# Early-fusion block on one Trainium2 core: dividing six hidden chunks four to two between ScalarE and VectorE, and all outputs to VectorE

## The chip, the cores and the metric

The kernel runs on one core of one Trainium2 chip. A core has five engines with instruction streams of their own that meet only at semaphores: TensorE (PE in the profile; its weight loads are shown apart as PEld), VectorE (DVE), ScalarE (ACT), GpSimd (POOL) and SyncE (SP), which here only issues transfers. Matrices lie in SBUF, TensorE writes its products into the eight banks of PSUM, and VectorE and ScalarE read them there. The metric is the device time of one execution in microseconds. Before the change the median of three runs is 147.73 us (147.22 to 148.04).

## What is computed

The reference turns 32 images into 16 tokens each (five shifted copies, patches, a layer norm, one linear layer), adds 32 text tokens to each image, and sends the 48 tokens of width 192 through one attention layer and one quantised feed-forward layer, both with a residual:

```python
h = _L0_tok_ref(x, gamma, beta, W, b)
h = jnp.concatenate([h, txt], axis=1)
h = h + _L0_attn_ref(_layernorm(h, axis=-1), w_qkv, w_proj, b_proj, temperature)
h = h + _L0_ffn_ref(_layernorm(h, axis=-1), b2, W1, b1, W2, gelu_lut)

# _L0_ffn_ref
q = jnp.clip(jnp.round(hidden_states / S_FC_IN) + ZP_FC_IN, -128, 127).astype(jnp.int32)
acc1 = (q - ZP_FC_IN) @ W1.T + b1                       # 192 -> 768
g_in = jnp.clip(jnp.round(acc1.astype(jnp.float32) * M1) + ZP_G_IN, -128, 127).astype(jnp.int32)
g_out = gelu_lut[g_in + 128]
acc2 = (g_out - ZP_G_OUT) @ W2.T                        # 768 -> 192
y = acc2.astype(jnp.float32) * (S_G_OUT * W2_S) + b2
```

The table that stands for the GELU has 64 entries. Where it has a single step, as with these inputs, a hidden value is one of two numbers, and the layer between the two matrix products is a comparison with a threshold.

## The kernel before

The 1,536 rows (32 images of 48 tokens) lie as 12 tiles of 128 rows. The tokens' linear layer and the layer norm come first, then eight rounds of attention over four images each, then the part that the change is about: the output projection of attention, a second layer norm, and the feed-forward layer. This last part is worked in three groups (`gi` 0 to 2) of four tiles, 512 rows each.

For one group the work runs as follows. VectorE adds the projection to `h` (`residual`, L1075), takes the statistics, and makes the factors; ScalarE normalizes three of the four tiles to int8 (`ln2_norm`, L816), VectorE the fourth (L1101); VectorE casts all four to bf16 (`quantize`, L1109). TensorE transposes them (`turn_q`, L1436) and ScalarE copies the transposes out of PSUM (`qt_copy`, L823). Then TensorE multiplies by the first weights (`ffn_in`, L1454): the 768 hidden columns are six chunks `n` of 128, two matmuls each, and each chunk of each group is a job, numbered `6 * gi + n`. A job writes one of the five banks of `HID_BANKS`, job modulo 5, so that it waits for the chunk five jobs before it to be read out (`wait_steps`).

The reading out is the comparison with the threshold. `SIGN = (1, 3, 5)` names the chunks that ScalarE makes, as a Sign with a bias (`signs`, L833), which gives -1 or 1; VectorE makes chunks 0, 2 and 4 (`steps_of`, L1142) as a comparison less 0.5, which gives -0.5 or 0.5. The second weights `w2t` of ScalarE's chunks are therefore halved when they are copied. That copy happens once, early in the attention rounds: `turn_weights` transposes three chunks at a time into one of two banks, in the order of odd and even chunks, and `w_copy` (L712) copies three chunks and scales them by 1 or 0.5.

TensorE multiplies the hidden values by the second weights (`ffn_out`, L1467) in two halves of two tiles, 12 matmuls each, into two banks, and a half of one group waits until the half of the group before has been read from its bank. For groups 0 and 1, ScalarE scales the half out of PSUM into `yo` (`scale_out`, L840, semaphore `yo_scaled`), and GpSimd adds `h` to it (`add_residual`, L629, semaphore `y_ready`). For group 2, VectorE scales and adds in one instruction (`finish`, L1150, semaphore `y_last`). Beforehand GpSimd has added a constant row to each tile of `h` (`add_constant`, L622). SyncE stores the token rows when group 0 is done (L487, four transfers), and the text rows when all is done (L491, three transfers; GpSimd issues the fourth, L639).

The order on each engine is the order in which the code issues the work; nothing reorders it. TensorE's order of the end is: the projections, `turn_q(0)`, jobs 0 to 4, `turn_q(1)`, jobs 5 to 10, fillers (`keep_clock`, L1186, which multiply ones), job 11, the first half of `ffn_out(0)`, `turn_q(2)`, the second half, jobs 12 to 17, `ffn_out(1)`, `ffn_out(2)`. VectorE's is `steps_of(0)`, `quantize(2)`, `steps_of(1)`, `steps_of(2)`, `finish(2)`. For each chunk VectorE passes a branch (L1124) that would lead to the long path of a table with several steps, also for the chunks that ScalarE makes.

Of the kernel before, what the change touches and what calls it, by code (L numbers as in the profile page):

```python
# [6 lines left out]
ALU = mybir.AluOpType  # L7
ACT = mybir.ActivationFunctionType
# [44 lines left out]
EPS = 1e-5  # L53
F = 768
FC = F // P
SIGN = (1, 3, 5)
LUT = 64
GT = 4
NG = T // GT
# [75 lines left out]
def build(nc, x, txt, gamma, beta, w_tok, b_tok, w_qkv, w_proj, b_proj, temp, b2, w1, b1, w2, lut, out):  # L135
    with ExitStack() as ctx:
# [3 lines left out]
        def sem(name):  # L140
            return ctx.enter_context(nc.semaphore(name))
# [219 lines left out]
        g_dve = sem("g_dve")  # L361
        g_act = sem("g_act")
        f2_ps = sem("f2_ps")
        yo_scaled = sem("yo_scaled")
        y_ready = sem("y_ready")
        y_last = sem("y_last")
        out_done = sem("out_done")
        out_pool = sem("out_pool")

# [97 lines left out]
        def _(sp):  # L467
# [17 lines left out]
            sp.wait_ge(y_ready, 2)  # L485
            for q in range(4):
                sp.dma_start(out_tok[:, q], yo[q:P:4, 0:TT, :]).then_inc(out_done, 16)  # L487
            sp.wait_ge(y_ready, 4)
            sp.wait_ge(y_last, 2)
            for q in range(3):  # L490
                sp.dma_start(out_txt[:, q], yo[q:P:4, TT:T, :]).then_inc(out_done, 16)  # L491
            sp.wait_ge(out_done, 16 * 7)
# [4 lines left out]
        def _(pool):  # L497
# [124 lines left out]
                    gp.tensor_tensor(h[:, t], h[:, t], cb[:, :], ALU.add).then_inc(h2_bias, 1)  # L622
                pool.wait_ge(h2_bias, GT * (gi + 1))

            def add_residual(gi):
                for k in range(2):
                    pool.wait_ge(yo_scaled, 2 * gi + k + 1)
                    r = slice(GT * gi + 2 * k, GT * gi + 2 * k + 2)
                    gp.tensor_tensor(yo[:, r], yo[:, r], h[:, r], ALU.add).then_inc(y_ready, 1)  # L629

            add_constant(0)
            add_constant(1)
            add_constant(2)
            add_residual(0)
            add_residual(1)

            pool.wait_ge(y_last, 2)
            pool.wait_ge(y_ready, 4)
            pool.dma_start(out_txt[:, 3], yo[3:P:4, TT:T, :]).then_inc(out_pool, 16)  # L639
            pool.wait_ge(out_pool, 16)  # L640

# [2 lines left out]
        def _(act):  # L644
# [59 lines left out]
            def w_copy(u):  # L704

                act.wait_ge(wt_ps, u + 1)
                bank = WT_BANKS[u % 2]
                if u < 2:
                    a.copy(w1t[:, :, 3 * u:3 * u + 3, :].rearrange("p c n k -> p n c k"),
                           psb[0:EC, bank, 0:6 * P].rearrange("p (n c k) -> p n c k", n=3, c=C2)).then_inc(wt_ready, 1)  # L710
                else:
                    a.mul(w2t[:, u % 2:FC:2, :], psb[:, bank, 0:3 * E].rearrange("p (n e) -> p n e", n=3),  # L712
                          0.5 if u % 2 in SIGN else 1.0).then_inc(wt_ready, 1)

            def q_copy(i):

# [116 lines left out]
                        a.activation(g[:, gi % 2, n, :], ps[:, HID_BANKS[job % len(HID_BANKS)], :], ACT.Sign,  # L833
                                     bias=afast[:, n:n + 1]).then_inc(g_act, 1)

            def scale_out(gi):
                for k in range(2):
                    act.wait_ge(f2_ps, 2 * gi + k + 1)
                    r = slice(GT * gi + 2 * k, GT * gi + 2 * k + 2)
                    a.activation(yo[:, r], ps[:, OUT_BANKS[k], 0:2 * E].rearrange("p (t e) -> p t e", t=2), ACT.Copy,  # L840
                                 scale=sfin[:, 0:1]).then_inc(yo_scaled, 1)

            ln2_std(0)
            ln2_norm(0)
            qt_copy(0)
# [6 lines left out]
            signs(0, SIGN[2:])  # L852
            signs(1)
            qt_copy(2)
            scale_out(0)
            signs(2)
            scale_out(1)

        @block.vector  # L860
        def _(dve):
# [283 lines left out]
            def finish(gi):  # L1145
                dve.wait_ge(h2_bias, GT * (gi + 1))
                for k in range(2):
                    r = slice(GT * gi + 2 * k, GT * gi + 2 * k + 2)
                    dve.wait_ge(f2_ps, 2 * gi + k + 1)
                    v.scalar_tensor_tensor(yo[:, r], ps[:, OUT_BANKS[k], 0:2 * E].rearrange("p (t e) -> p t e", t=2),  # L1150
                                           sfin[:, 0:1], h[:, r], ALU.mult, ALU.add).then_inc(y_last, 1)

            residual(0)
            residual(1)
# [14 lines left out]
            normalize_last(2)  # L1169
            steps_of(0)  # L1170
            quantize(2)
            steps_of(1)
            steps_of(2)
            finish(2)

        @block.tensor
        def _(pe):
# [57 lines left out]
            def turn_weights(u):  # L1236

                if u >= 2:
                    pe.wait_ge(wt_ready, u - 1)
                bank = WT_BANKS[u % 2]  # L1240
                for k in range(3):
                    for c in range(C2):
                        if u < 2:
                            last = tr(psb[0:EC, bank, (2 * k + c) * P:(2 * k + c + 1) * P], w1b[:, 3 * u + k, c * EC:(c + 1) * EC], identb[:, :])
                        else:
                            last = tr(psb[:, bank, k * E + c * EC:k * E + (c + 1) * EC], w2b[:, c, 2 * k + u % 2:F:FC], identb[0:EC, 0:EC])
                last.then_inc(wt_ps, 1)

            def tokens(t):
# [208 lines left out]
            def ffn_out(gi, halves=(0, 1)):  # L1458
                pe.wait_ge(h2_ready, 4)
                pe.wait_ge(g_dve, (FC - len(SIGN)) * (gi + 1))  # L1460
                pe.wait_ge(g_act, len(SIGN) * (gi + 1))
                for k in halves:
                    if gi >= 1:
                        pe.wait_ge(yo_scaled, 2 * (gi - 1) + k + 1)
                    for t in range(2):
                        for n in range(FC):
                            last = mm(ps[:, OUT_BANKS[k], t * E:(t + 1) * E], g[:, gi % 2, n, (2 * k + t) * P:(2 * k + t + 1) * P],  # L1467
                                      w2t[:, n], start=(n == 0), stop=(n == FC - 1))
                    last.then_inc(f2_ps, 1)
# [44 lines left out]
```

## Time and profile before

| | |
|---|---|
| median of three runs | 147.73 us (147.22 to 148.04) |
| profiled execution, its own time | 147.07 us |
| its span | 145.30 us |
| TensorE busy | 134.3 us, 92% of the span |
| VectorE busy | 105.5 us, 73% |
| ScalarE busy | 82.2 us, 57% |
| GpSimd busy | 83.0 us, 57% |
| granted TensorE clock, mean | 0.996 of full speed |

The span is the time between the first and the last instruction of the profiled execution, and 1.77 us of its time lie around it. The shares are averages over stages that are limited by different engines. What the change touches lies in the last 20 us or so, and there the chain of waits and the timelines of single engines say more than the shares: a chain shows, back from the last instruction, who released whom; a timeline shows in brackets how long an engine stood idle before a group of instructions and who ended that.

### The profile page before, as it was taken

The numbers are of one execution on the slowest core, as the hardware profiler recorded it, in microseconds if no ns is written. First come the engines' busy times: TensorE is split into PE (matmuls) and PEld (weight loads), VectorE is DVE, ScalarE is ACT, GpSimd is POOL, SyncE is SP. The second block draws the span as 40 slices with busy tenths as digits, with TensorE's granted clock in tenths as the row PEclk, the third lists the DMA queues.
The fourth block names the chain that finished last, engine by engine and source line by source line (L and its number), as shares of the span: only waits on it lengthen the run. The fifth ranks groups of instructions, "written<-read, shape, count | busy, mean of one in ns | idle before, by whom it ended". The sixth has DMA issues, their size and how long they took to land.

```text
span 145.3 us, 4705 instructions
## 1 busy us (share of the span) xinstructions
PE 134.3 (92%) x1892; PEld 111.1 (76%) x1892; DVE 105.5 (73%) x275; ACT 82.2 (57%) x197; POOL 83.0 (57%) x109
## 2 busy tenths in 40 slices
PE   7989998999999979899999999998999999899960
PEld 5169755789968967788888888886889996667660
DVE  5719999997998388787878787878901899990630
ACT  0046496966863554656575747486875046866710
POOL 7991798977859166665757484848300000666561
PEclk9999999999999999999999999999999999999998
DMA  2999999920000000000000000000000000000025
GB/s 54 305 314 231 252 269 295 288 68 5 0 0 0 5 0 5 0 5 5 2 5 5 0 5 0 5 7 5 0 5 0 0 5 0 2 2 0 31 82 217
DMA packets 4936, 8.98 MB, mean 62 GB/s; under 512 B 1489, under 2 KB 2546, under 8 KB 4914
## 3 DMA queue, kind: packets, MB, share of 16 engines
q1 hardware_dynamic: 4050, 6.71, 16.8%
q10 hardware_dynamic: 816, 1.78, 4.5%
q8 instruction: 15, 0.25, 0.7%
q0 software_dynamic: 48, 0.20, 0.3%
q14 instruction: 7, 0.06, 0.1%
HBM read 7.50 MB, written 1.18 MB: 60 GB/s over the span
## 4 chain that ended last, share of the span: by engine, by line
PE 67%; DVE 18%; ACT 6%; issue 3%; POOL 3%; DVEq 0%; ACTq 0%; POOLq 0%
PE ps L1186 9%; PE ps L1296 7%; PE ps L1311 7%; PE ps L1348 7%; PE ps L1366 5%; PE ps L1251 4%; PE ps L1454 4%; PE ps L1292 4%; PE ps L1467 3%; PE ps L1196 3%; PE ps L1334 3%; DVE stats L1079 3%; DVE h L1075 2%; PE ps L1215 2%; PE ps L1224 2%
## 5 line engine op out<-in xcount | busy, mean ns | idle before, releaser
L602 POOL TENSOR_TENSOR xs_mem<-xs_mem,rs 128x576 f32<-128x576 f32 x15 | 17.0, 1152 | 12.8 <-DVE rs L1037 12.8
L595 POOL TENSOR_TENSOR wa_mem<-wa_mem,mx 128x576 f32<-128x576 f32 x15 | 17.3, 1152 | 10.3 <-DVE mx L1029 10.2
L751 ACT COPY wa_mem<-ps 128x192 f32<-128x192 f32 (+1 forms) x32 | 12.3, 403 | 15.4 <-PE ps L1348 14.9
L1186 PE MATMUL ps<-ones 128*128 128x128 f32 x126 | 19.5, 309 | 1.0 <-POOL ones L508 1.0
L1186 PEld LDWEIGHTS ps<-ones 128*128 128x128 f32 x126 | 17.9, 220 | 1.6 <-POOL ones L508 1.0
L622 POOL TENSOR_TENSOR h<-h,cb 128x192 f32<-128x192 f32 x12 | 6.7, 591 | 21.3 <-DVE qb L1109 21.3
L1035 DVE TENSOR_REDUCE rs<-xs_mem 128x12 f32<-128x576 f32 x16 | 11.6, 723 | 6.6 <-ACT xs_mem L741 6.6
L1022 DVE TENSOR_TENSOR wa_mem<-ps,dmask 128x576 f32<-128x576 f32 x16 | 12.0, 753 | 4.0 <-PE ps L1334 4.0
L1348 PE MATMUL ps<-ident,xs_mem 128*128 128x128 f32 x96 | 13.5, 277 | 0.6 <-POOL xs_mem L602 0.6
L1311 PE MATMUL ps<-wqkv,hnt_mem 96*64 96x96 f32 x256 | 12.3, 249 | 1.5 <-DVE wa_mem L1015 1.1
L1311 PEld LDWEIGHTS ps<-wqkv,hnt_mem 96*64 96x64 f32 x256 | 10.9, 137 | 2.2 <-issue 1.1
L1296 PE MATMUL ps<-hnt_mem,wqkv 96*128 96x192 f32 x64 | 12.5, 339 | 0.0
L1029 DVE TENSOR_REDUCE mx<-wa_mem 128x12 f32<-128x576 f32 x16 | 12.1, 753 | 0.6
L1251 PE MATMUL ps<-we,xt 108*128 108x192 f32 x72 | 12.2, 329 | 0.0
L1348 PEld LDWEIGHTS ps<-ident,xs_mem 128*128 128x128 f32 x96 | 10.8, 141 | 1.7 <-issue 0.8
L1251 PEld LDWEIGHTS ps<-we,xt 108*128 108x128 f32 x72 | 11.6, 190 | 0.5 <-issue 0.5
L741 ACT ACTIVATE xs_mem<-wa_mem 128x576 f32<-128x576 f32 x16 | 11.1, 709 | 0.5 <-POOL wa_mem L595 0.4
L1296 PEld LDWEIGHTS ps<-hnt_mem,wqkv 96*128 96x128 f32 x64 | 10.2, 189 | 0.9
L1142 DVE TENSOR_SCALAR xs_mem<-ps,tfast 128x512 bf16<-128x512 f32 x9 | 6.5, 743 | 4.4 <-PE ps L1454 4.2
L1454 PE MATMUL ps<-qt,w1t 96*128 96x512 bf16 x36 | 8.6, 379 | 0.7 <-DVE xs_mem L1142 0.6
L1366 PE MATMUL ps<-wa_mem,vb 128*32 128x48 f32 x384 | 8.7, 209 | 0.2
L1366 PEld LDWEIGHTS ps<-wa_mem,vb 128*32 128x32 f32 x384 | 6.5, 109 | 3.0 <-ACT wa_mem L751 1.9
(172 smaller groups left out, 281.4 us busy)
## 6 DMA issues: line engine op xcount, KB each, us to landing
wa_mem<-in_L_tok_W SPq DMA_DIRECT2D x14, 108.0 KB, 6.8
h<-in_txt SPq DMA_DIRECT2D x1, 768.0 KB, 8.1
wa_mem<-in_L_tok_W ACTq DMA_DIRECT2D x6, 108.0 KB, 7.9
w1i<-in_L_ffn_W SPq DMA_DIRECT2D x1, 576.0 KB, 8.1
w2i<-in_L_ffn_W SPq DMA_DIRECT2D x1, 576.0 KB, 7.7
out_h<-wa_mem SPq DMA_DIRECT2D x3, 192.0 KB, 2.5
wa_mem<-in_L_tok_W SPq DMA_DIRECT2D x7, 72.0 KB, 7.3
xs_mem<-in_x ACTq DMA_DIRECT2D x1, 432.0 KB, 5.8
```

Source lines behind the costliest of these rows:

```text
L595: gp.tensor_tensor(sm[:, buf], sm[:, buf], mx[:, buf].unsqueeze(2).broadcast_to([P, HEADS, NTOK]), ALU.subtract).then_inc(shifted, 1)
L602: gp.tensor_tensor(pr[:, i % 4, :, 0:NTOK], pr[:, i % 4, :, 0:NTOK], rs[:, buf].unsqueeze(2).broadcast_to([P, HEADS, NTOK]), ALU.mult).the ...
L751: a.copy(pt[:, buf, pairs], ps[:, bank, 0:count * P].rearrange("p (j m k) -> p j m k", j=count, m=2)[:, :, :, 0:NTOK]).then_inc(pt_ready, 1)
L1022: v.tensor_tensor(sm[:, buf].rearrange("p (j e) k -> p j (e k)", e=2), ps[:, B_S:B_S + 5, :].rearrange("p b k -> p (b k)")[:, FIRST_PIECE[ ...
L1029: v.tensor_reduce(mx[:, buf], sm[:, buf], AX.X, ALU.max).then_inc(max_ready, 1)
L1186: mm(ps[:, bank, 0:P], ones[:, :], ones[:, :], start=True, stop=True)
L1251: last = mm(ps[:, 4 + t, 0:E], xt[:, t, ch], we[:, ch], start=(ch == 0), stop=(ch == NCH - 1))
L1296: last = mm(ps[:, bank, 0:4 * NTOK], wqkv[:, c, at:at + P], images(c, i, 4), start=(c == 0), stop=(c == 1))
L1311: last = mm(ps[KPAD * eo:KPAD * eo + KPAD, B_QA + b, AT_V + m * EC:AT_V + (m + 1) * EC], hnt[:, c, image * KPAD:(image + 1) * KPAD], wqkv[ ...
L1348: last = tr(ps[:, B_PT + j // 4, (j % 4) * P:(j % 4) * P + P], pr[:, i % 4, slot_of(2 * j, buf):slot_of(2 * j, buf) + 2, :].rearrange("p e ...
L1366: last = mm(ps[32 * k:32 * k + 32, bank, at:at + NTOK], vb[:, i // 2 % 2, buf, m, j].rearrange("p e d -> p (e d)"), pt[:, buf, j, m], star ...
L1454: last = mm(ps[:, HID_BANKS[job % len(HID_BANKS)], :], w1t[:, c, n], qt[:, gi % 2, c, :], start=(c == 0), stop=(c == 1))
```

## The change

ScalarE now makes chunks 1, 2, 4 and 5, VectorE 0 and 3. The second weights are copied in two lots that fit this: chunks 0 and 3, then chunks 1, 2, 4 and 5. VectorE makes all outputs with the instruction that it used for group 2; `scale_out` and `add_residual` go, and all outputs count on `y_ready`, on which TensorE's next group, the stores and GpSimd's transfer wait. On VectorE group 0's outputs stand between chunk 0 and chunk 3 of group 1, and group 1's follow the chunks of group 2. The core of the diff:

```diff
-SIGN = (1, 3, 5)
+SIGN = (1, 2, 4, 5)
+
+LOTS = ((0, 1), (1, 3))
...
-            sp.wait_ge(y_ready, 4)
-            sp.wait_ge(y_last, 2)
+            sp.wait_ge(y_ready, 6)
...
-            def add_residual(gi):
-                for k in range(2):
-                    pool.wait_ge(yo_scaled, 2 * gi + k + 1)
-                    r = slice(GT * gi + 2 * k, GT * gi + 2 * k + 2)
-                    gp.tensor_tensor(yo[:, r], yo[:, r], h[:, r], ALU.add).then_inc(y_ready, 1)
-
             add_constant(0)
             add_constant(1)
             add_constant(2)
-            add_residual(0)
-            add_residual(1)
-
-            pool.wait_ge(y_last, 2)
-            pool.wait_ge(y_ready, 4)
+
+            pool.wait_ge(y_ready, 6)
             pool.dma_start(out_txt[:, 3], yo[3:P:4, TT:T, :]).then_inc(out_pool, 16)
...
-                    a.mul(w2t[:, u % 2:FC:2, :], psb[:, bank, 0:3 * E].rearrange("p (n e) -> p n e", n=3),
-                          0.5 if u % 2 in SIGN else 1.0).then_inc(wt_ready, 1)
+                    b0, b1 = LOTS[u - 2]
+                    a.mul(w2t[:, :, :].rearrange("p (a b) e -> p a b e", b=3)[:, :, b0:b1],
+                          psb[:, bank, 0:2 * (b1 - b0) * E].rearrange("p (a b e) -> p a b e", a=2, e=E),
+                          0.5 if b0 in SIGN else 1.0).then_inc(wt_ready, 1)
...
-            def scale_out(gi):
-                for k in range(2):
-                    act.wait_ge(f2_ps, 2 * gi + k + 1)
-                    r = slice(GT * gi + 2 * k, GT * gi + 2 * k + 2)
-                    a.activation(yo[:, r], ps[:, OUT_BANKS[k], 0:2 * E].rearrange("p (t e) -> p t e", t=2), ACT.Copy,
-                                 scale=sfin[:, 0:1]).then_inc(yo_scaled, 1)
-
...
             qt_copy(2)
-            scale_out(0)
             signs(2)
-            scale_out(1)
...
-                                           sfin[:, 0:1], h[:, r], ALU.mult, ALU.add).then_inc(y_last, 1)
+                                           sfin[:, 0:1], h[:, r], ALU.mult, ALU.add).then_inc(y_ready, 1)
...
             steps_of(0)
             quantize(2)
-            steps_of(1)
+            steps_of(1, (0,))
+            finish(0)
+            steps_of(1, range(1, FC))
             steps_of(2)
+            finish(1)
             finish(2)
...
                     if gi >= 1:
-                        pe.wait_ge(yo_scaled, 2 * (gi - 1) + k + 1)
+                        pe.wait_ge(y_ready, 2 * (gi - 1) + k + 1)
```

Two places of the order that this gives. On VectorE, the rows from the first chunk of group 1 on; the TENSOR_SCALAR that reads `ps` and `tfast` is that chunk, `g_dve` the count of VectorE's chunks, the COMPARE_AND_BRANCH the branch of the next chunk, and what follows it the long path that these inputs skip. Before:

```order
L1124 UNCONDITIONAL_BRANCH [waits g_dve]
L1142 TENSOR_SCALAR xs_mem<-ps,tfast 128x512
L1140 UNCONDITIONAL_BRANCH
L1124 COMPARE_AND_BRANCH
L1129 MEMSET wa_mem 128x512 [waits f1_ps]
```

and now:

```order
L1107 UNCONDITIONAL_BRANCH [waits g_dve]
L1125 TENSOR_SCALAR xs_mem<-ps,tfast 128x512
L1123 UNCONDITIONAL_BRANCH
L1133 SCALAR_TENSOR_TENSOR wa_mem<-ps,sfin,h 128x384 [waits f2_ps,h2_bias]
L1133 SCALAR_TENSOR_TENSOR wa_mem<-ps,sfin,h 128x384 [waits f2_ps]
L1107 COMPARE_AND_BRANCH
```

The two outputs of group 0, which wait for TensorE's last-layer matmuls (`f2_ps`), now stand between chunk 0 and the branches that lead to chunk 3. On TensorE, jobs 12, 13 and 14 (group 2, chunks 0 to 2), two matmuls each; `g_act` and `g_dve` count the chunks that ScalarE and VectorE have made. Before:

```order
L1454 MATMUL ps<-qt,w1t 128x512 [waits g_act,qt_ready]
L1454 MATMUL ps<-qt,w1t 128x512
L1454 MATMUL ps<-qt,w1t 128x512 [waits g_dve]
L1454 MATMUL ps<-qt,w1t 128x512
L1454 MATMUL ps<-qt,w1t 128x512 [waits g_act]
L1454 MATMUL ps<-qt,w1t 128x512
```

and now:

```order
L1441 MATMUL ps<-qt,w1t 128x512 [waits g_act,qt_ready]
L1441 MATMUL ps<-qt,w1t 128x512
L1441 MATMUL ps<-qt,w1t 128x512 [waits g_act]
L1441 MATMUL ps<-qt,w1t 128x512
L1441 MATMUL ps<-qt,w1t 128x512 [waits g_dve]
L1441 MATMUL ps<-qt,w1t 128x512
```

Job 13 changes its wait from VectorE to ScalarE, and job 14, whose bank was that of job 9 (group 1, chunk 3), from ScalarE to VectorE.

## Rows read from the trace of the kernel before

**Rows 1.** The page, part 1: busy us, share of the span, instructions of each engine.

```profile
PE 134.3 (92%) x1892; PEld 111.1 (76%) x1892; DVE 105.5 (73%) x275; ACT 82.2 (57%) x197; POOL 83.0 (57%) x109
```

**Rows 2.** Chain of waits in order of time, its end: start us, us, what.

```profile
125.40 0.18 issue
125.58 0.06 DVEq L1124
...
126.59 0.14 issue
...
132.73 1.02 ACT qt L823
...
136.55 3.98 PE ps L1467 x48
140.56 0.63 DVE wa_mem L1150
```

**Rows 3.** Timeline of TensorE: start us, us, instructions [idle before, releaser].

```profile
126.73 2.75 PE L1454 MATMUL ps<-qt,w1t 96*128 96x512 bf16 x12 [0.57 <-DVE xs_mem L1142]
...
132.53 1.15 PE L1467 MATMUL ps<-w2t,xs_mem 128*128 128x192 bf16 x12
```

**Rows 4.** Timeline from 135 us on, all engines, the rest of TensorE's running blocks.

```profile
134.66 1.89 PE L1454 MATMUL ps<-qt,w1t 96*128 96x512 bf16 x8
...
136.39 4.12 PE L1467 MATMUL ps<-w2t,xs_mem 128*128 128x192 bf16 x48
```

**Rows 5.** Timeline of VectorE.

```profile
121.93 0.38 DVE L1101 TENSOR_SCALAR q<-h,rq,bq 128x192 int8<-128x192 f32 x1
...
125.31 0.61 DVE L1101 TENSOR_SCALAR q<-h,rq,bq 128x192 int8<-128x192 f32 x1
...
134.64 2.48 DVE L1142 TENSOR_SCALAR xs_mem<-ps,tfast 128x512 bf16<-128x512 f32 x3 [4.16 <-PE ps L1454]
139.65 0.62 DVE L1150 SCALAR_TENSOR_TENSOR wa_mem<-ps,sfin,h 128x384 f32<-128x384 f32 x1 [2.54 <-PE ps L1467]
```

**Rows 6.** Timeline of ScalarE.

```profile
124.19 1.25 ACT L833 ACTIVATE xs_mem<-ps,afast 128x512 bf16<-128x512 f32 x2
...
127.55 1.44 ACT L833 ACTIVATE xs_mem<-ps,afast 128x512 bf16<-128x512 f32 x2
```

**Rows 7.** Groups by line from 124 us on (busy us, mean ns), and L1142 alone (min/median/max ns).

```profile
L1467 PE MATMUL ps<-w2t,xs_mem 128*128 128x192 bf16 x72 | 6.4, 246 | 0.0
L1454 PE MATMUL ps<-qt,w1t 96*128 96x512 bf16 x26 | 6.1, 379 | 0.7 <-DVE xs_mem L1142 0.6
L833 ACT ACTIVATE xs_mem<-ps,afast 128x512 bf16<-128x512 f32 x9 | 6.0, 683 | 2.4 <-PE ps L1454 2.3
L629 POOL TENSOR_TENSOR wa_mem<-wa_mem,h 128x384 f32<-128x384 f32 x4 | 3.9, 993 | 3.2 <-ACT wa_mem L840 3.2
L840 ACT ACTIVATE wa_mem<-ps,sfin 128x384 f32<-128x384 f32 x4 | 2.2, 578 | 0.6 <-PE ps L1467 0.6
...
L1142 DVE TENSOR_SCALAR xs_mem<-ps,tfast x9: 735/739/751, 125.8 to 136.4; 128x512 bf16<-128x512 f32 x9
```

**Rows 8.** Timelines of GpSimd and of SyncE's queue.

```profile
128.51 4.55 POOL L622 TENSOR_TENSOR h<-h,cb 128x192 f32<-128x192 f32 x8 [1.59 <-DVE qb L1109]
...
136.33 3.19 SPq L487 DMA_DIRECT2D out_h<-wa_mem  x4
141.27 1.75 SPq L491 DMA_DIRECT2D out_h<-wa_mem  x3
```

**Rows 9.** The weight copies: ScalarE's timeline, and the chain behind them.

```profile
52.95 1.20 ACT L712 ACTIVATE w2t<-ps 128x576 bf16<-128x576 bf16 x2
54.02 1.27 ACT L741 ACTIVATE xs_mem<-wa_mem 128x576 f32<-128x576 f32 x2
...
55.74 0.47 ACT vb L731
```

**Rows 10.** Stretch 52.40:54.20: its length, busy PE, PEld, DVE, ACT, POOL, granted clock, DMA.

```profile
52.40:54.20 1.80, 0.75 (x15) 0.65 (x14) 1.58 (x4) 1.60 (x5) 1.50 (x2) 1.00 0.00 0
```

More of the change, by code:

```diff
@@ L363, in build @@
         f2_ps = sem("f2_ps")
-        yo_scaled = sem("yo_scaled")
         y_ready = sem("y_ready")
-        y_last = sem("y_last")
         out_done = sem("out_done")
@@ L1240, in turn_weights @@
                 bank = WT_BANKS[u % 2]
-                for k in range(3):
+                chunks = range(3 * u, 3 * u + 3) if u < 2 else [3 * k + n for k in range(2) for n in range(*LOTS[u - 2])]
+                for k, n in enumerate(chunks):
                     for c in range(C2):
                         if u < 2:
-                            last = tr(psb[0:EC, bank, (2 * k + c) * P:(2 * k + c + 1) * P], w1b[:, 3 * u + k, c * EC:(c + 1) * EC], identb[:, :])
+                            last = tr(psb[0:EC, bank, (2 * k + c) * P:(2 * k + c + 1) * P], w1b[:, n, c * EC:(c + 1) * EC], identb[:, :])
                         else:
-                            last = tr(psb[:, bank, k * E + c * EC:k * E + (c + 1) * EC], w2b[:, c, 2 * k + u % 2:F:FC], identb[0:EC, 0:EC])
+                            last = tr(psb[:, bank, k * E + c * EC:k * E + (c + 1) * EC], w2b[:, c, n:F:FC], identb[0:EC, 0:EC])
                 last.then_inc(wt_ps, 1)
```

## The prediction

> **What bounds the kernel now.** I read the page's shares first: TensorE is busy for 92% of the span, VectorE for 73% [rows 1]. An average says little about the last 20 us, where the change lies, so the chain of waits comes next [rows 2]. From 126.73 on it runs through TensorE [rows 3]: jobs of the first feed-forward layer (L1454), fillers (L1186), one ScalarE copy of 1.02 us (L823) from 132.73, then 12 matmuls of L1454 and 48 of L1467 without a gap [rows 2, 4], VectorE's last output instruction (0.63 us) and the store. What the change must therefore touch to gain is TensorE's own work or one of the few waits between; what it can lose is any new wait of TensorE there. VectorE and ScalarE both have room: VectorE stands idle for 4.16 us before 134.64 [rows 5].
>
> I number a chunk (group, chunk), and its job is 6 x group + chunk. A job uses hidden bank job mod 5, so TensorE may begin a job only when the chunk five jobs earlier has been read out.
>
> **Work that changes engine.** ScalarE gets three signs more (0.68 us each) and loses four scalings (0.58 us each): 2.05 against 2.31 us. VectorE loses three chunks (0.74 us each, 2.23 us) and gets four outputs more (0.62 us each, 2.47 us). GpSimd loses four adds of 0.99 us [rows 5, 7]. None of these stands in the chain of the last stage before [rows 2], so a shorter sum is worth nothing by itself; what counts is who is released when.
>
> **Step 1, the second ScalarE chunk of group 0.** TensorE's 12 matmuls from 126.73 take 2.75 us [rows 3] and one lasts 0.38 [rows 7], so starts lie (2.75 - 0.38) / 11 = 0.215 us apart, a job 0.43. Job 10, the sixth there, starts at 126.73 + 10 x 0.215 = 128.88 and needs chunk (0,5). Before, that chunk was ScalarE's first after its normalizations, at 127.55 [rows 6]. Now (0,4) is first and (0,5) second. The pair from 124.19 spans 1.25 us at 0.68 each [rows 6, 7], so the second starts 0.57 after the first: 128.12, over at 128.80. TensorE needs 0.14 after such an end (L1142 to L1454, the "issue" row of the chain [rows 2]): 128.94. The cost is **0.06 us**, and nothing gives it back, since fillers, (1,5), the first output half and the transposes follow in order on TensorE. Bounds 0.03 to 0.10.
>
> **Step 2, the new order on VectorE.** VectorE now does (1,0), then both outputs of group 0, then (1,3), then group 2. The second output waits for the second half of the group's last-layer matmuls, which ends at 132.53 + 1.15 = 133.68 [rows 3]. A VectorE instruction with one wait starts 0.04 after such an end (TensorE over at 136.55 + 3.98 = 140.53, output at 140.56 [rows 2]): 133.72, over at 134.34 at 0.62 [rows 5]. Before (1,3) stand three branches (L1124), for the skipped chunks 1 and 2 and its own; one takes 0.18 + 0.06 us in the chain [rows 2]. So (1,3) starts between 134.26, the engine's own end with the overlap of chunks in one run, and 133.72 + 3 x 0.24 = 134.44. I take 134.36, near the engine's end. It is over 0.74 later, at 135.10, and TensorE can go on at 135.24.
>
> Who waits for it: job 14, chunk (2,2), whose bank was job 9's, which is (1,3). Before, ScalarE had emptied that bank some 5 us ahead; now it is VectorE, behind an output. Without a wait job 14 starts at 134.66 [rows 4]. The stall is 135.24 - 134.66 = **0.58 us**; with the earliest values (output at 133.68, overlap, over at 134.96) it is 0.44, with the latest 0.67. Both sides move alike with step 1. Queued behind (1,3) on VectorE are (2,0) and (2,3): (2,0) runs from 135.03 to 135.78, and TensorE wants its bank at job 17, 135.24 + 3 x 0.43 = 136.53, so no second stall. On ScalarE the last chunk (2,5) follows (2,4) by 0.57 and is over some 0.7 us before the last group's output matmuls want it.
>
> **Step 3, the outputs release the output banks.** Group 2's output matmuls wait for group 1's outputs, now on VectorE. If group 1's start at S, their first half ends at S + 1.15, as above. The output instruction has two waits here; in the trace it starts 0.13 after such an end (48 matmuls of 0.246 in 4.12 us from 136.39 lie 0.082 apart, so the half before the last ends at 139.52, and the output starts at 139.65 [rows 4, 5, 7]). S + 1.28 + 0.62 + 0.14 = S + 2.04, while 24 x 0.0825 brings TensorE there at S + 1.98: **0.06 us**, bounds 0 to 0.10. The second half follows 0.99 later with one wait and costs nothing.
>
> **Step 4, what is hidden or nothing.** The token outputs are ready at about 134.4 and not 136.3, but their stores (3.19 us of issuing from 136.33) are out well before the text stores begin at 141.27 [rows 8]; the cover is the 1.7 us between. The text stores now have one wait instead of two; they began 0.09 after the output's end (140.56 + 0.62 [rows 2, 5]), so at most 0.09 is to be had. I take 0, since only the second wait goes, not the signal's way. The weight copies become one of 2 and one of 4 chunks instead of two of 3, together 1.20 us; number and elements stay. Behind them ScalarE's exponentials are over at 54.02 + 1.27 = 55.29, and its next copy starts at 55.74 when TensorE releases it [rows 9]: 0.4 us more would still be hidden there. GpSimd's constants (until 133.06 [rows 8]) come before every output that needs them.
>
> **Sum.** 0.06 + 0.58 + 0.06 + 0 = **0.70 us**, bounds 0.38 to 0.87. The profiled execution took 147.07 us with a span of 145.30; it becomes 147.77 and 146.00. It lies 0.66 below the median of the runs, 147.73, so the forecast is 147.73 + 0.70 = **148.43 us**, 0.47% slower. A measurement of this kernel can tell about 0.5%, 0.74 us, from no change, so the likeliest single case lies just inside "within", and its own spread crosses the line.
>
> **Rivals.** *Slower, ScalarE's pace.* In the pair from 127.55 (1.44 us) the second chunk starts 0.75 after the first [rows 6]. There it waited for its job; but if two chunks right after the normalizations do come 0.75 apart, (0,5) ends at 128.98, job 10 starts at 129.12, step 1 costs 0.24 and the time is 148.61, slower by 0.6%. It decides from a pace of 0.61, where the sum passes 0.74. For it: ScalarE now has six chunks in a row there; against: 0.57 is shown for two ready jobs. Chance 0.13.
> *Not slower, the stall is covered.* If (1,3) were over by 134.52, job 14 would not wait and only steps 1 and 3 remain, 0.03 (with the stores' 0.09) to 0.12: 147.76 to 147.85. This needs VectorE to end its output 0.58 us sooner than TensorE's half allows, or TensorE to come later for another reason; no row shows either. Chance 0.15, mostly for a reading error of mine.
> *Not slower, GpSimd's silence.* Beside GpSimd's adds L1101 took 0.61 us, alone 0.38 [rows 5]. If the three VectorE chunks from 134.64 were stretched as much by the adds that now go, 3 x 0.23 = 0.69 would come back: 147.74. But all nine chunks, three of them beside those adds, last 0.735 to 0.751 [rows 7]. Chance 0.03. The Trainium skill (SBUF — State Buffer, "Who interferes with whom") bears on it: a VectorE instruction meets GpSimd only in a two-port mode or with two SBUF inputs, and these chunks and outputs read PSUM; by that nothing comes back, as the rows have it.
> *Much slower, the clock.* Were TensorE granted its lower clock, 1.2 for 2.4 GHz, after the new stall, the work from 134.66 to 140.51 would double, 5.9 us more: 154.3. Against it: of the 1.80 us from 52.40 TensorE was busy for 0.75, so it idled 1.05, at a granted clock of 1.00 [rows 10]. Chance 0.01. The Trainium skill (TensorE: Matmul & The Clock Gate, "HAM oscillation") has waits between bursts as what costs the clock; the trace shows no fall after a longer wait than this.
> A gain from something unseen: 0.02. That the change would not do what it says is excluded by the order of instructions, and the short path of the chunks is the one that ran before.
>
> **How the numbers follow.** The forecast has 0.66; its bounds and the spread of the runs (147.22 to 148.04) leave 0.38 of that within 0.5% and 0.28 beyond. ScalarE's pace gives 0.11 slower and 0.02 within, the covered stall 0.13 within and 0.02 faster, GpSimd 0.03 within, the clock 0.01 slower, the unseen 0.02 faster. Faster 0.04, within 0.56, slower 0.40. The range reaches from the covered stall less the runs' spread, 147.6, to ScalarE's pace and a step 2 at its upper bound, 149.0.
>
> **What would show it.** A wait of TensorE of 0.44 to 0.67 us in the middle of the last L1454 block, released by a VectorE chunk that starts at once after an output; a gap of under 0.1 us at job 10; the last block of 48 matmuls some 0.6 us later; and the same 4.1 us from last output to end. If that block has no gap, step 2 is wrong. If VectorE's output of group 0 starts much before 133.7, I misread who releases it. If the time falls, something outside the last 20 us moved.

## The result and the profile after

The changed kernel takes 148.51 us (median of 12 runs, 147.58 to 149.08), the kernel before 147.47 us in the same comparison (12 runs, 146.69 to 148.04). The ratio is 1.0056, 95% interval 1.0032 to 1.0080: slower by 0.83 us, with an interval of 0.47 to 1.18 us. (The ratio is an estimate from the same runs and not the quotient of the two medians, which lie 1.04 us apart.) The forecast of 148.43 and its range hold the time. The sign is settled; whether the loss is above or below the 0.5% that a measurement can tell is not, by these runs alone.

The page of the profile after, its first lines (busy us, share of the span, instructions); before they were [rows 1], with a span of 145.30:

```profile
span 147.1 us, 4705 instructions
...
PE 135.4 (92%) x1892; PEld 111.9 (76%) x1892; DVE 106.4 (72%) x276; ACT 81.6 (55%) x196; POOL 79.0 (54%) x105
```

The end of the chain of waits (start us, us, what), beside [rows 2]:

```profile
127.61 2.75 PE ps L1441 x12
...
133.60 1.02 ACT qt L815
134.67 0.62 PE ps L1441 x2
135.29 0.31 issue
135.60 0.76 DVE xs_mem L1125
136.41 1.90 PE ps L1441 x8
138.31 4.02 PE ps L1454 x48
142.36 0.63 DVE wa_mem L1133
```

Where 12 matmuls of the first layer stood without a gap before, VectorE now stands in the chain, with a chunk (L1125, the short path's comparison, L1142 before). TensorE's timeline has the same place (start us, us, instructions, idle before and its releaser), beside [rows 3, 4]:

```profile
127.61 2.75 PE L1441 MATMUL ps<-qt,w1t 96*128 96x512 bf16 x12 [0.57 <-DVE xs_mem L1125]
...
133.40 1.15 PE L1454 MATMUL ps<-w2t,xs_mem 128*128 128x192 bf16 x12
134.67 1.04 PE L1441 MATMUL ps<-qt,w1t 96*128 96x512 bf16 x4
136.41 1.90 PE L1441 MATMUL ps<-qt,w1t 96*128 96x512 bf16 x8 [0.70 <-DVE xs_mem L1125]
138.14 4.17 PE L1454 MATMUL ps<-w2t,xs_mem 128*128 128x192 bf16 x48
```

Four matmuls, jobs 12 and 13, run; job 14 waits for VectorE. Before, job 14 followed job 12 after 0.87 (133.79 to 134.66); so here it would have started at 135.54. It started at 136.41, **0.87 us late**. The 0.70 in brackets is the part in which the pipeline was empty. VectorE's timeline shows why, beside [rows 5]:

```profile
134.59 0.62 DVE L1133 SCALAR_TENSOR_TENSOR wa_mem<-ps,sfin,h 128x384 f32<-128x384 f32 x1 [0.74 <-PE ps L1454]
135.60 1.44 DVE L1125 TENSOR_SCALAR xs_mem<-ps,tfast 128x512 bf16<-128x512 f32 x2 [0.39 <-PE ps L1441]
```

The output of group 0 starts 0.04 after TensorE's half (133.40 + 1.15 = 134.55), is over at 135.21, and then VectorE does nothing for 0.39 us before chunk (1,3). The releaser named in the bracket, TensorE's job, had been over for some 5 us: job 9 lies in the first block. That idle time is the surprise of this case.

**The stage and the span.** From here on "the stage" is the time from job 5's first matmul (126.73 before, 127.61 after) to the end of VectorE's last output (start + 0.62): 140.56 + 0.62 - 126.73 = 14.45 us before, 142.36 + 0.62 - 127.61 = **15.37 us** after, 0.92 more. The two profiled spans differ by 1.8. The other 0.9 arises 110 us earlier, in a block of 32 filler matmuls that the change doesn't touch; the chain from 10 us on, first of the kernel before:

```profile
10.89 5.54 PE ps L1186 x32
```

and of the kernel after:

```profile
10.85 6.47 PE ps L1172 x32
```

Within the block the matmuls start 0.213 us apart at first and then 0.112, at nearly double the pace; in the slice from 15 us the kernel before is at the quicker pace (11 matmuls), the kernel after still at the slower (6). The views print a granted clock of 1.00 all along, but they print that also where the trace has no entry: its record of the granted clock begins with an entry of 1.00 (2.4 GHz) at 14.56 us in the kernel before and at 16.48 in the kernel after, and that is where the pace changes. What was granted earlier is not recorded. Windows of 1 us (length, busy PE, PEld, DVE, ACT, POOL with their instructions, granted clock, DMA share, GB/s), before and then after:

```profile
15.00:16.00 1.00, 1.00 (x11) 1.00 (x11) 1.00 (x3) 0.00 (x0) 0.65 (x1) 1.00 1.04 258
```

```profile
15.00:16.00 1.00, 1.00 (x6) 1.00 (x6) 1.00 (x4) 0.00 (x0) 1.00 (x2) 1.00 1.05 258
```

### The profile page after: what moved, and what is told of

It is laid out like the page before. It is cut to its first block, busy times and chain, and to the rows that moved or that the text cites. A ratio compares the mean times of both kernels' runs of the same rounds, so it can differ in the third digit from the quotient of the medians.

```text
span 147.1 us, 4705 instructions
## 1 busy us (share of the span) xinstructions
PE 135.4 (92%) x1892; PEld 111.9 (76%) x1892; DVE 106.4 (72%) x276; ACT 81.6 (55%) x196; POOL 79.0 (54%) x105
## 3 DMA queue, kind: packets, MB, share of 16 engines
HBM read 7.50 MB, written 1.18 MB: 59 GB/s over the span
## 4 chain that ended last, share of the span: by engine, by line
PE 66%; DVE 19%; ACT 6%; issue 4%; POOL 3%; DVEq 0%; POOLq 0%; ACTq 0%
PE ps L1172 10%; PE ps L1283 7%; PE ps L1298 7%; PE ps L1335 7%; PE ps L1353 5%; PE ps L1238 4%; PE ps L1279 4%; PE ps L1441 4%; PE ps L1454 3%; PE ps L1182 3%; PE ps L1321 3%; DVE stats L1062 3%; DVE h L1058 2%; PE ps L1201 2%; PE ps L1210 2%
## 5 line engine op out<-in xcount | busy, mean ns | idle before, releaser
L1172 PE MATMUL ps<-ones 128*128 128x128 f32 x126 | 20.5, 320 | 1.0 <-POOL ones L507 1.0
L1172 PEld LDWEIGHTS ps<-ones 128*128 128x128 f32 x126 | 18.8, 230 | 1.6 <-POOL ones L507 1.0
L1298 PEld LDWEIGHTS ps<-wqkv,hnt_mem 96*64 96x64 f32 x256 | 10.9, 137 | 2.2 <-issue 1.1
L1335 PEld LDWEIGHTS ps<-ident,xs_mem 128*128 128x128 f32 x96 | 10.8, 141 | 1.7 <-issue 0.8
L1441 PE MATMUL ps<-qt,w1t 96*128 96x512 bf16 x36 | 8.8, 380 | 1.4 <-DVE xs_mem L1125 1.3
L825 ACT ACTIVATE xs_mem<-ps,afast 128x512 bf16<-128x512 f32 x12 | 7.6, 683 | 2.8 <-PE ps L1441 2.8
```

Source lines behind the costliest of these rows:

```text
L1172: mm(ps[:, bank, 0:P], ones[:, :], ones[:, :], start=True, stop=True)
L1298: last = mm(ps[KPAD * eo:KPAD * eo + KPAD, B_QA + b, AT_V + m * EC:AT_V + (m + 1) * EC], hnt[:, c, image * KPAD:(image + 1) * KPAD], wqkv[ ...
L1335: last = tr(ps[:, B_PT + j // 4, (j % 4) * P:(j % 4) * P + P], pr[:, i % 4, slot_of(2 * j, buf):slot_of(2 * j, buf) + 2, :].rearrange("p e ...
L1441: last = mm(ps[:, HID_BANKS[job % len(HID_BANKS)], :], w1t[:, c, n], qt[:, gi % 2, c, :], start=(c == 0), stop=(c == 1))
```

## The experiments

A run's time contains that early block, whose length differs from one execution to the next. The table takes it out: span less block less stage is the same within 0.2 us in nine profiled executions of nine kernels, so these two stretches account for nearly all of the differences between spans. The kernels that the labels name follow; all times in us, block and stage from rows of each trace as above, and "clock" is when the trace's record of the granted clock begins.

```
kernel                    span    block   stage   rest     clock
before                    145.3   5.54    14.45   125.3    14.56
after                     147.1   6.47    15.37   125.3    16.48
e1_chunk3_first           145.2   5.34    14.49   125.4    14.18
e2_path_left_out          145.7   5.36    14.99   125.4    14.18
e3_store_later            147.0   6.26    15.37   125.4    16.11
e4_signs_only             145.9   6.13    14.45   125.3    15.84
e5_outputs_only           147.0   6.43    15.33   125.2    16.39
e6_no_fillers             144.3   5.85    13.16   125.3    15.18
e7_before_no_fillers      144.5   5.99    13.10   125.4    15.56
```

Block and clock go together in all nine: from 14.18 and 5.34 on, each microsecond by which the entry comes later makes the block 0.49 us longer, within 0.03. That is what half the pace until the entry gives, so the block's spread is read as TensorE at its lower level, 1.2 GHz, until then; it is read from the pace, as no entry covers that time. Where the record does show 0.50, in e10_after_short below, one kind of matmul starts 0.320 us apart in place of 0.162. The block begins at 10.8 to 10.9 us in all nine; why the entry comes at 14.18 in one execution and at 16.48 in another stays open.

### The stall taken away

Chunk (1,3) is put ahead of group 0's outputs on VectorE; nothing else moves.

```diff
-            steps_of(1, (0,))
+            steps_of(1)
             finish(0)
-            steps_of(1, range(1, FC))
```

> The changed kernel with one edit: VectorE makes chunk 3 of group 1 before the outputs of group 0, not behind them. In the changed kernel TensorE waits 0.87 us at job 14, released by that chunk. Theory (the wait at job 14 is the loss): the last block of first-layer matmuls runs without a gap, 12 matmuls in 2.76 us, and the time comes to about 0.85 us under the changed kernel, within 0.1% of the kernel before. Rival (the outputs on VectorE cost by themselves, as whoever stands behind them is late): the gap moves to job 17, whose bank waits for chunk 0 of group 2, and at least 0.4 us of the loss stays.

Measured: 147.14 us against 147.48 of the kernel before, ratio 1.0001 (0.9968 to 1.0035), stage 14.49. TensorE's timeline has its block without a gap again:

```profile
133.62 2.76 PE L1440 MATMUL ps<-qt,w1t 96*128 96x512 bf16 x12
136.22 4.17 PE L1453 MATMUL ps<-w2t,xs_mem 128*128 128x192 bf16 x48
```

So the place of (1,3) behind the outputs carries the whole loss of the stage except 0.04. The four signs, four outputs and ScalarE's six chunks in a row cost nothing that shows when that one order is mended.

### The two halves of the change, each alone

First the signs: the kernel before with `SIGN = (1, 2, 4, 5)` and the weight copies that this needs (the same lines as in the diff of the change), while outputs stay with ScalarE and GpSimd.

> The kernel before with the first half of the change alone: ScalarE makes chunks 1, 2, 4 and 5 and VectorE 0 and 3, with the weight copies that fit, but ScalarE scales and GpSimd adds the outputs of groups 0 and 1 as before. Theory (only the place of the outputs on VectorE costs): no gap at job 14, the last block of first-layer matmuls in 2.76 us, the time within 0.1% of the kernel before. Rival (four chunks are too many for ScalarE, which also has four scalings here): a wait of TensorE on ScalarE at job 10 or in the last group, 0.2 us or more.

Measured: 147.42 us, ratio 1.0008 (0.9969 to 1.0046), stage 14.45. No gap:

```profile
134.40 2.76 PE L1458 MATMUL ps<-qt,w1t 96*128 96x512 bf16 x12
137.00 4.12 PE L1471 MATMUL ps<-w2t,xs_mem 128*128 128x192 bf16 x48
```

Then the outputs: the changed kernel with the old signs and copies.

```diff
-SIGN = (1, 2, 4, 5)
-
-LOTS = ((0, 1), (1, 3))
+SIGN = (1, 3, 5)
...
```

> The kernel before with the second half of the change alone: chunks stay three and three, and VectorE makes all outputs, with group 0's between its first chunk and its other chunks of group 1. Chunks 2 and 4 of group 1 now stand behind the outputs. Theory (what stands behind an output on VectorE keeps TensorE waiting): chunk 2 holds the bank of job 13, one job earlier than in the changed kernel, so the wait is there and longer by about a job: 0.87 us or a little more, of which the first job's place is 0.43 and the order of the program 0 to 0.1, since the new piece of the program is reached behind chunk 2; the stage from job 5 to the last output takes about 15.3 us against 14.44 in the kernel before. Rival (the loss needs four chunks on ScalarE): no such wait, stage 14.5 us.

One run: 148.80 us, stage 15.33, nearly the stage of the whole change. Here VectorE also has chunk (1,2), so TensorE waits one job sooner, at job 13. TensorE and then VectorE:

```profile
134.62 0.60 PE L1436 MATMUL ps<-qt,w1t 96*128 96x512 bf16 x2
135.88 2.33 PE L1436 MATMUL ps<-qt,w1t 96*128 96x512 bf16 x10 [0.66 <-DVE xs_mem L1121]
```

```profile
134.54 0.62 DVE L1129 SCALAR_TENSOR_TENSOR wa_mem<-ps,sfin,h 128x384 f32<-128x384 f32 x1 [0.74 <-PE ps L1449]
135.08 3.69 DVE L1121 TENSOR_SCALAR xs_mem<-ps,tfast 128x512 bf16<-128x512 f32 x5
```

Job 13 came 1.26 after job 12, where 2 x 0.215 = 0.43 is needed: 0.83 late. Here VectorE took up its chunk as soon as the output let it, without the 0.39. So the outputs are the half that costs, by their place in VectorE's order.

### What the 0.39 us is

Between the output and chunk (1,3), three things lie: the signal that lets SyncE store the token outputs, three branches, and the passage from one stretch of VectorE's program to another. The first suspect was the store, which SyncE issued at about that time (135.24). It is held back by one output:

```diff
-            sp.wait_ge(y_ready, 2)
+            sp.wait_ge(y_ready, 3)
```

> The changed kernel, with the token stores held back until the first output of group 1 is done. In the changed kernel SyncE issues the first token store at 135.24, just as VectorE should have begun chunk 3 of group 1, which began at 135.60. Theory (a new piece of the program): VectorE stays idle for 0.39 us before that chunk, and TensorE waits 0.87 us at job 14. Rival (issuing a store holds up VectorE's next instruction): the idle time falls below 0.1 us and the wait to about 0.58.

One run: 148.76 us, stage 15.37 as after the change. SyncE's queue, then VectorE:

```profile
139.91 2.48 SPq L487 DMA_DIRECT2D out_h<-wa_mem  x4
```

```profile
135.45 1.44 DVE L1125 TENSOR_SCALAR xs_mem<-ps,tfast 128x512 bf16<-128x512 f32 x2 [0.39 <-PE ps L1441]
```

The store went 4.7 us later, the 0.39 stayed. The store is not the cause.

Second suspect: the position in VectorE's program. VectorE's program holds a branch and the long path for every chunk, also for those that ScalarE makes; there it only jumps over the long path. Group 0's second chunk is one of them. `steps_of(0)` without index 1 leaves its branch and long path out, 12 instructions that compute nothing in these runs, and everything behind stands 12 places earlier.

```diff
-            steps_of(0)
+            steps_of(0, (0, 2, 3, 4, 5))
```

> The changed kernel, with the branch and the long path of chunk 1 of group 0 left out of VectorE's program. These inputs never run that path; its 12 instructions only make the program shorter, so that what follows lies 12 places further forward. 
In the trace, the chunk now starts at once after the output, and an idle time of the same kind, with nothing named that it waits for, stands before the next chunk; VectorE, then TensorE:

```profile
133.53 0.62 DVE L1133 SCALAR_TENSOR_TENSOR wa_mem<-ps,sfin,h 128x384 f32<-128x384 f32 x1 [0.74 <-PE ps L1454]
134.16 0.75 DVE L1125 TENSOR_SCALAR xs_mem<-ps,tfast 128x512 bf16<-128x512 f32 x1
135.22 0.75 DVE L1125 TENSOR_SCALAR xs_mem<-ps,tfast 128x512 bf16<-128x512 f32 x1 [0.32 <-issue]
```

```profile
133.60 1.04 PE L1441 MATMUL ps<-qt,w1t 96*128 96x512 bf16 x4
134.96 1.90 PE L1441 MATMUL ps<-qt,w1t 96*128 96x512 bf16 x8 [0.32 <-DVE xs_mem L1125]
```

Job 14 comes 1.36 after job 12 in place of 0.87: a stall of 0.49, against 0.87 with the idle time. The stage is 14.99, shorter by 0.38. The three branches ahead of the chunk are still there, so they are not the 0.39 either. So the hold-up belongs to a position in the program and not to a chunk, a wait or a store; that it would come back at the next chunk was not expected. e11_path_out_short below, the same program with a shorter early block, has the same 0.32 at the same chunk. What happens there the page hints at: it lists an instruction queue (q14) of 7 packets and 0.06 MB, 8 KB each. One of them lies in 136 to 137 us after the change, in 135 to 136 here, and in 130 to 131 in the kernel e1_chunk3_first, where VectorE's idle time stands earlier too, though job 9 had been over for 0.6 us:

```profile
129.50 0.75 DVE L1125 TENSOR_SCALAR xs_mem<-ps,tfast 128x512 bf16<-128x512 f32 x1 [0.70 <-PE ps L1440]
```

e4_signs_only, with no output near, has the same 0.70 at this chunk, where it costs nothing, since TensorE wants that bank only later. In all seven traces with (1,3) held up, with outputs ahead of it or without, the packet starts 0.58 to 0.60 us after (1,3) does; in the two with the path left out it starts 0.14 to 0.15 after (2,0), the chunk that is held up there. In the kernel before a packet lies in 130 to 131, and in e5_outputs_only in 136 to 137; about a microsecond ahead of each, VectorE was at work on a run of chunks and shows no gap.

That VectorE's instructions are held up when its program passes from one fetched piece into the next, and that this shows only where the engine has no work in hand, fits the places, but it is argued and not shown. The packet itself starts when the held-up chunk already runs, so the chunk did not wait for that packet, and the page does not say whose instructions q14 carries. What is shown is the dependence on the position.

The run time did not follow the trace: 148.42 us (4 runs, 147.44 to 148.81), ratio 1.0108 (1.0071 to 1.0144), where the stage asks for 0.5 to 0.6 us above the kernel before. That was a miss until the early block was shortened, below.

### The change without the early block's spread

The block of 32 fillers ahead of the window transposes is halved in three kernels alike: the kernel before, the changed one, and the one with the path left out. The fillers write nothing that is used.

```diff
-            keep_clock(16, 0)
+            keep_clock(8, 0)
```

> The kernel before with 16 in place of 32 filler matmuls ahead of the window transposes; the fillers write nothing that is used. The last stage is untouched: 14.45 us from job 5's first matmul to the end of VectorE's last output. Theory (the length of the block of 32 is what spreads the runs): some 0.7 us below the kernel before, about 146.8, and the runs lie within 0.6 us of each other instead of 1.1 to 1.4. Rival (the spread comes from elsewhere): the same spread as before.

> The changed kernel with the same shortened block. Theory: with the block's spread gone the change shows in the run times as in the stage, 15.37 us: median 0.95 us (0.8 to 1.1) above the run named e9_before_short. Rival (the prediction's sum is right and the stage's extra 0.25 is one execution's): 0.7 above.

> The changed kernel without the 12 VectorE instructions of group 0's second chunk on the path that is never taken, and with the same shortened block. Theory (order alone costs 0.49, the hold-up the rest, and e2's 148.42 was the block): stage 14.99 us, median 0.5 to 0.6 above e9_before_short and 0.35 to 0.45 below e10_after_short. Rival (leaving the path out costs time outside the stage, as e2's runs said): as slow as e10_after_short or slower.

Measured, medians with lowest and highest: 146.64 us (146.38 to 146.94) for the kernel before so shortened, 147.60 (147.28 to 148.03, and one at 150.25; 147.57 without it) for the changed one, 147.19 (146.91 to 147.48) with the path left out. Against the kernel before, 147.60 in this comparison (146.68 to 148.22), the ratios are 0.9936 (0.9910 to 0.9963), 1.0006 (0.9984 to 1.0029) and 0.9973 (0.9953 to 0.9992). The runs now lie within 0.6 to 0.8 us of each other instead of 1.5, and the change costs 147.60 - 146.64 = **0.96 us** (0.93 without the run at 150.25) with no overlap between the runs of the two, the order alone 0.55. The stages, 15.37 - 14.45 = 0.92 and 15.00 - 14.45 = 0.55, say the same. So e2's 148.42 was no cost of leaving the path out. In the four profiled kernels with the short block the block takes 3.78 us each time, and the record of the clock begins only behind it (15.01 to 16.69 us): its own length no longer varies.

The run at 150.25 is the profiled one of the changed kernel, and shows what a shorter block risks: TensorE waited 1.81 us for GpSimd's last addition into a weight tile, until 28.26, and from 29.14 to 32.55 us the granted clock was 0.50, 1.2 GHz in place of 2.4. In the three others with the short block GpSimd was earlier by 0.7 to 1.1 us, and the wait there is 0.47 to 1.22, at a granted clock of 1.00. That the longer wait brought the clock down is argued from this one case. The wait itself makes up another part of the 2.65 us. Timeline of TensorE, and windows of 1 us with columns as above:

```profile
28.26 4.84 PE L1238 MATMUL ps<-we,xt 108*128 108x192 f32 x18 [1.81 <-POOL we L549]
```

```profile
29.00:30.00 1.00, 1.00 (x5) 1.00 (x5) 1.00 (x3) 0.17 (x1) 0.90 (x2) 0.57 0.99 214
30.00:31.00 1.00, 1.00 (x4) 1.00 (x4) 1.00 (x3) 0.00 (x0) 0.93 (x4) 0.50 0.68 157
31.00:32.00 1.00, 1.00 (x4) 1.00 (x4) 1.00 (x3) 0.00 (x0) 1.00 (x5) 0.50 0.21 80
```

Of the 39 runs of the four kernels with the short block, this is the one that stands apart; the comparison of 147.60 with 146.64 doesn't hang on it.

### The fillers ahead of job 11

The chain of both kernels holds 12 fillers between jobs 10 and 11. They are taken out once from e1_chunk3_first and once from the kernel before.

```diff
             ffn_in(1, range(FC - 1))
-            keep_clock(6, 3)
             ffn_in(1, (FC - 1,))
```

> The kernel with chunk 3 before the outputs, and without the 12 filler matmuls (1.34 us) that TensorE runs ahead of job 11. Theory (with VectorE's and ScalarE's chunks out by then, nothing else is late there): VectorE's chunk 0 of group 1 is over 2.24 us after job 5 starts and job 11 could start at 2.59 instead of 3.93; ScalarE's chunks are over at 4.4 and its copy of the transposes starts 1.34 earlier; the stage from job 5 to the last output falls from 14.49 to about 13.15 us and the time by 0.9%. Rival (the fillers keep the clock): the matmuls after them run at a lower granted clock, and the stage stays above 14 us.

> The kernel before without the same 12 filler matmuls. Theory (the fillers' time is not a matter of the change): the stage from job 5 to the last output falls from 14.44 to about 13.1 us, as in the changed order. Rival (only with four chunks on ScalarE does TensorE find all banks free): it falls by less than 1 us.

Measured: 146.05 us, ratio to before 0.9903 (0.9865 to 0.9942), and 146.31 us, 0.9904 (0.9867 to 0.9941). The stages are 13.16 and 13.10, so the fillers cost 1.33 and 1.35 us, with the change's parts or without. TensorE runs on into job 11, here in e6_no_fillers, and the granted clock of the windows behind stays at 1.00 (columns as above):

```profile
126.98 3.18 PE L1440 MATMUL ps<-qt,w1t 96*128 96x512 bf16 x14 [0.56 <-DVE xs_mem L1125]
```

```profile
128.00:130.00 2.00, 2.00 (x11) 0.82 (x9) 1.30 (x3) 2.00 (x4) 1.29 (x3) 1.00 0.00 0
130.00:132.00 2.00, 2.00 (x28) 2.00 (x27) 1.29 (x2) 1.71 (x4) 1.92 (x4) 1.00 0.02 4
132.00:134.00 2.00, 1.89 (x14) 0.97 (x12) 1.06 (x2) 0.79 (x2) 1.25 (x3) 1.00 0.00 0
```

Last, e6_no_fillers with the short early block as well (`keep_clock(8, 0)`).

> The kernel without the fillers ahead of job 11, and with 8 instead of 16 fillers (16 instead of 32 matmuls) in the block at 10.9 us. That block took 5.54 us in the profile of the kernel before and 6.47 in that of the changed kernel, and everything after it came 0.9 us later. ScalarE's first centred window is ready at 13.8 us, TensorE takes it only behind the block. Theory (the block delays the chain, and its length differs between executions): the transposes start some 2 us earlier, the time falls by 1 to 2% more, and the spread of the runs shrinks below 1 us. Rival (the block brings the clock up before the transposes): the transposes and the following products take longer by what the block saved, and the time stays within 0.5%.

Measured: 145.31 us (145.08 to 145.48, 5 runs), ratio 0.9849 (0.9822 to 0.9875), 1.5% below the kernel before and the shortest of all. Beyond e6_no_fillers it gains 0.74 us, where 1 to 2% were expected. The first transposes behind the block come at 14.50 in place of 16.55 there:

```profile
10.92 3.78 PE L1171 MATMUL ps<-ones 128*128 128x128 f32 x16
14.50 1.07 PE L1200 MATMUL ps<-ident,xc_mem 128*108 128x128 f32 x6
```

Of those 2 us more than half is lost again further on. The six transposes take 1.07 us here and 0.82 in e6_no_fillers: the record of the clock begins only at 15.01, so the rival, that the block brings the clock up ahead of them, holds in part. The rest of that way was not followed.

## Why the prediction came out as it did

**The sum.** Forecast 0.70 us, bounds 0.38 to 0.87; measured 0.92 in the stage, 0.93 to 0.96 in the run times once the early block is short, 0.83 (0.47 to 1.18) in the direct comparison. Against the stage the sum was 0.22 too small, and the stage's loss lies over its upper bound. The time agrees to 0.08 us by luck: the forecast started from the median of three runs, 147.73, and twelve runs have 147.47, 0.26 lower, which makes up for the sum. Likeliest was a loss just inside 0.5%; in the short-block kernels it is 0.63 to 0.65%, so there the case "slower by over 0.5%", with a chance of 0.40, is what happened. The direct comparison by itself leaves it open.

**Step 1, the second ScalarE chunk: forecast 0.06, measured 0.00.** Job 12 starts 134.67 - 127.61 = 7.06 us after job 5 in the kernel after, and 133.79 - 126.73 = 7.06 before. ScalarE's row, beside [rows 6]:

```profile
128.43 2.97 ACT L825 ACTIVATE xs_mem<-ps,afast 128x512 bf16<-128x512 f32 x5
```

Its chunks start (2.97 - 0.68) / 4 = 0.57 apart, as forecast, so (0,5) is over at 128.43 + 0.57 + 0.68 = 129.68, 0.08 ahead of job 10 at 127.61 + 2.15 = 129.76. That distance was forecast too. What failed is the 0.14 that TensorE was said to need after such an end: 0.08 was enough. The rival "ScalarE's pace", which needed 0.61 or more between chunks, is out with the same row.

**Step 2, the order on VectorE: mechanism right, size wrong twice.** The wait stands where it was said to, in the middle of the last L1441 block (L1454 before), released by a chunk behind an output. Forecast 0.58, measured 0.87. The order alone is 0.49 (e2_path_left_out): the output started 0.04 after TensorE's half and the chunk right at the output's end, as forecast, but TensorE went on 0.05 after the chunk (134.16 + 0.75 = 134.91, then 134.96) and not 0.14. That is the same mis-sized term as in step 1; it had been taken from the "issue" row ahead of job 5. TensorE had not waited longer there (idle for 0.57, against 0.70 ahead of job 14 after the change). Job 5 waits for ScalarE's copy of the transposes as well as for VectorE's chunk, jobs 10 and 14 for a chunk alone; whether that makes the difference was not tried. The two errors have opposite signs. The other, 0.38 too little, is the idle time ahead of (1,3): the three branches there were priced at the engine's end plus 0.02 (0.10 at most), and the position in the program was not on the list at all. My statement of what would be seen, a chunk "that starts at once after an output", was wrong, though e2_path_left_out does show it, in a program that is 12 instructions shorter there.

**Step 3, the outputs release the output banks: forecast 0.06, measured 0.05.** The last 48 matmuls take 4.17 us against 4.12 [rows 4].

**Step 4, hidden or nothing: right.** From VectorE's last output to the end of the span it is 147.13 - 142.98 = 4.15 us after and 145.30 - 141.18 = 4.12 before. The token stores are issued at 135.24 and over long before the text stores at 143.00. The signs with the weight copies alone cost nothing (e4_signs_only).

**The other rivals.** The covered stall fell with the 0.87. GpSimd's silence gave nothing back: VectorE's chunks last 0.748 us in the median against 0.739 [rows 7], though GpSimd adds no outputs any more. The clock stayed at 1.00 in every microsecond from 134 to 138 us, through the wait of 0.70. The Trainium skill (TensorE: Matmul & The Clock Gate, "HAM oscillation") has waits between bursts as what costs the clock; its example has longer waits than the ones named here. In these traces the clock held through one of 1.22 us (e11_path_out_short), and fell 0.9 us after the end of the one of 1.81 in e10_after_short, in one run of 13.

## What to carry to other kernels

When work moves to an engine that is less busy, ask what stands *behind* it in that engine's order and who waits for that: here one chunk behind two outputs cost 0.5 us, although the engine was idle for 3.4 us before them, and moving that chunk ahead of them gave it all back. Price the time from a release to the next start from a row whose instruction waits for the same things; the same pair of engines has 0.14 us at one job and 0.05 at another here. Where runs of one kernel spread more than the effect, look for the stretch whose length varies between profiles of the same code, ask whether a printed clock of 1.00 there rests on an entry of the trace, and compare stages of the trace, or kernels in which that stretch is cut, rather than whole times.

## What was not expected of the hardware

- VectorE stood idle for 0.39 us between two instructions that had all they needed; with 12 instructions that compute nothing taken out ahead the time stood at the next chunk instead (0.32, in two kernels), and where TensorE wants that chunk only later (e1_chunk3_first, e4_signs_only) it costs nothing.
- A block of 32 matmuls of ones, the same code in every kernel, took from 5.34 to 6.47 us in the profiled executions; that is most of the 1.5 us by which runs of one kernel differ. Its length goes with the moment at which the trace's record of the granted clock begins (14.18 to 16.48 us), where the pace nearly doubles; the 1.00 printed for the time before rests on no entry. What sets that moment stays open.
- TensorE did not need the 12 fillers ahead of job 11 to keep its clock: without them the granted clock stayed at 1.00 and 1.33 to 1.35 us went away. With a short early block it fell to 0.50 in the one run of 39 that stands apart in time, 0.9 us after a wait of 1.81 us.
